# Experts batch by batch inside the router's block, a reordered query group start, and a different q/k split in both layers

## The edit

- Layer 0's projection keeps the whole q and k and their two parts in two buffers instead of one, and GpSimd, not VectorE, subtracts the high part to make the low one.
- In both attentions, at key tile 1 of each query group, TensorE does one maximum and two scores ahead of the first half of the values of tile 0; at the other tiles the order stays.
- Layer 0's attended rows are loaded in the block that follows the attention, four groups first, the others between loads of expert weights.
- The router's counts over earlier tiles come from 31 accumulated matmuls, not from an addition tree on VectorE; batch 0's positions are made ahead of the last group's normalization.
- The experts' block is gone: its work stands in the router's block as 32 items (batch, expert) of 256 slots. All weights are loaded at once, and the items of a batch wait for that batch's scatter alone. Rows and results have a ring of four buffers, and a load of rows follows the scaling of the item four before it.
- Layer 1's q and k are three float32r matmuls on high and low parts in place of one float32 matmul; VectorE makes the low part of h ahead of the routing, and TensorE waits for it ahead of q and k.
- The last stage's scaling and store on GpSimd are written out without a loop.

```diff
 def project_layer0(nc, m, io, ai):
...
-        ln, sp = ln_buffers(ctx, nc, "qkv0", ring=2), split_buffers(ctx, nc, "qkv0")
+        ln = ln_buffers(ctx, nc, "qkv0", ring=2)
...
+        whole, parts = sb("whole", [P, 2, 4, G]), sb("parts", [P, 2, 4, NPART, G], F32R)
+        whole_ready, hi_ready, lo_ready = sem("whole_ready"), sem("hi_ready"), [sem(f"lo_ready{r}") for r in range(2)]
+        stored = [sem(f"stored{r}") for r in range(2)]
+        PAIRS_OF = B * GPB // 2
+        place = lambda i, slot: (2 * i + slot, i // (GPB // 2), i % (GPB // 2) * 2 + slot)
...
-            with sync.Fori(0, GPB) as q:
-                store_values(sync, io, va, v_copied, v_stored, q, 0, q)
-                split_store(sync, io, sp, q, 0, q, paired=True)
-            store_and_load_ahead(sync, io, ai, va, v_copied, v_stored, sp, paired=True)
+            def store_group(i, slot):
+                n, b, q = place(i, slot)
+                store_values(sync, io, va, v_copied, v_stored, n, b, q)
+                for a in range(4):
+                    sync.wait_ge(lo_ready[slot], i * 4 + a + 1)
+                    for part, (dram, row0) in enumerate((((io.q_hi, 0), (io.q_lo, NSHIFT)), ((io.k_hi, 0), (io.k_lo, 0)))[a // 2]):
+                        rows = dram[ds(b, 1)].rearrange("a h c t -> (a h) c t")[:, row0:row0 + HD, ds(q * G, G)]
+                        dst = rows[:, a % 2 * (HD // 2):(a % 2 + 1) * (HD // 2)]
+                        sync.dma_start(dst, parts[:, slot, a, part].bitcast(F32)).then_inc(stored[slot], 16)
...
+                    for slot in range(2):
+                        sync.wait_ge(stored[slot], GPB // 2 * 16 * 4 * NPART)
+                    load_keys(sync, io, ai, ai.k[0], 0, 0)
+                else:
+                    load_queries(sync, io, ai, 0, q - 1)
+            store_shift(sync, io, ai, 0, 0)
             sync.wait_ge(v_stored, B * GPB * 16 * NHG)
-            sync.wait_ge(sp.stored, B * GPB * 16 * 4 * NPART)
+            for slot in range(2):
+                sync.wait_ge(stored[slot], PAIRS_OF * 16 * 4 * NPART)
...
             set_shift_rows(nc, ai.k[0], ai)
+            pool.wait_ge(ai.rows_set, 2)
+            with pool.Fori(0, PAIRS_OF) as i:
+                for slot in range(2):
+                    n = 2 * i + slot
+                    for a in range(4):
+                        pool.wait_ge(hi_ready, n * 4 + a + 1)
+                        nc.gpsimd.tensor_tensor(parts[:, slot, a, 1], whole[:, slot, a], parts[:, slot, a, 0].bitcast(F32),
+                                                ALU.subtract).then_inc(lo_ready[slot], 1)
...
                     for a in range(2):
...
-                        dve.wait_ge(sp.lo_ready, n * 4)
-                        nc.vector.tensor_tensor(sp.whole[:, 2 * a], prod[:, 0], prod[:, 1], ALU.subtract).then_inc(sp.whole_ready, 1)
-                        nc.vector.tensor_tensor(sp.whole[:, 2 * a + 1], prod[:, 2], prod[:, 3], ALU.add).then_inc(sp.whole_ready, 1)
-                    for a in range(4):
-                        split_vector_lo(nc, dve, sp, n, a)
+                        dve.wait_ge(lo_ready[slot], i * 4)
+                        nc.vector.tensor_tensor(whole[:, slot, 2 * a], prod[:, 0], prod[:, 1], ALU.subtract).then_inc(whole_ready, 1)
+                        nc.vector.tensor_tensor(whole[:, slot, 2 * a + 1], prod[:, 2], prod[:, 3], ALU.add).then_inc(whole_ready, 1)
...
+            def split_hi(i, slot, a):
+                act.wait_ge(whole_ready, (2 * i + slot) * 4 + a + 1)
+                act.wait_ge(stored[slot], i * (16 * 4 * NPART))
+                nc.scalar.activation(parts[:, slot, a, 0], whole[:, slot, a], ACT.Copy).then_inc(hi_ready, 1)
...
                     if j > 0:
                         store_result(sync, n - 1, it, j - 1)
                     store_shift(sync, io, ai, n + 1, (j + 1) % NB)
-                    if j > (NG - 1) * GPB:
+                    if last and j > (NG - 1) * GPB:
                         load_result(sync, n - 1, it, j - 1 - (NG - 1) * GPB)
                 store_result(sync, n, it, NB - 1)
-                load_result(sync, n, it, GPB - 1)
-            sync.wait_ge(att_loaded, NIT * GPB * 16)
+                if last:
+                    load_result(sync, n, it, GPB - 1)
+            sync.wait_ge(o_stored, NIT * NB * 16 * HG)
+            if last:
+                sync.wait_ge(att_loaded, NIT * GPB * 16)
...
                         a, b = ahead(0), ahead(1)
-                        values_behind(0)
-                        scores(n, j, u, 2)
-                        scores(n, j, u, 3)
-                        next(a)
-                        next(a)
+                        if u == 1:
+                            next(a)
+                            next(a)
+                            scores(n, j, u, 2)
+                            scores(n, j, u, 3)
+                            values_behind(0)
+                        else:
+                            values_behind(0)
+                            scores(n, j, u, 2)
+                            scores(n, j, u, 3)
+                            next(a)
+                            next(a)
...
-        step, put_ready, rows_put = sem("step"), sem("put_ready"), sem("rows_put")
+        step, put_ready, rows_put = sem("step"), sem("put_ready"), [sem(f"rows_put{b}") for b in range(B)]
+        ITEMS, RING, IT = B * E0, 4, CAP // P
+        rows = sb("rows", [P, RING, IT, D])
...
+        EH = E0 // 2
+        w_gf, w_pr = sb("w_gf", [P, E0, KH, 2 * HID]), sb("w_pr", [P, E0, D])
+        att = sb("att", [P, GPB, TPG, D])
+        att_in, w_in = [sem(f"att_in{r}") for r in range(GPB)], sem("w_in")
+        slot_hT = sb("slot_hT", [P, 2, KH, CAP])
+        act_gate, hid = sb("act_gate", [P, 2, CAP]), sb("hid", [P, 2, CAP])
+        y = sb("y", [P, RING, IT, D])
...
         @block.sync
         def _(sync):
+            def load_rows(b, q):
+                sync.dma_start(att[:, q], io.att_rows[b, q * G:(q + 1) * G].rearrange("(t p) d -> p t d", p=P)).then_inc(att_in[q], 16)
             sync.dma_start(w[:], io.l0_wo).then_inc(loaded, 16)
+            load_rows(0, 0)
             sync.dma_start(w_router[:], io.w_router).then_inc(loaded, 16)
+            for q in range(1, GPB):
+                load_rows(0, q)
+            gate_fc = io.w_gate_fc.rearrange("e p k n -> p e k n")
+            weights = [(w_gf[:, 0:EH], gate_fc[:, 0:EH]), (w_gf[:, EH:E0], gate_fc[:, EH:E0]), (w_pr[:], io.w_proj.rearrange("e p n -> p e n"))]
+            for q in range(GPB):
+                if q < len(weights):
+                    sync.dma_start(*weights[q]).then_inc(w_in, 16)
+                sync.wait_ge(a_turned, q + 1)
+                load_rows(1, q)
+            def load(i):
+                b, e, r = i // E0, i % E0, i % RING
+                if e == 0:
+                    sync.wait_ge(rows_put[b], 16 * 2 * TPB)
+                sync.dma_start(rows[:, r], tiles(io.slot_rows)[e][:, b * IT:(b + 1) * IT]).then_inc(item_loaded[r], 16)
+            for i in range(RING):
+                load(i)
+            for i in range(ITEMS):
+                b, e, r = i // E0, i % E0, i % RING
+                sync.wait_ge(y_scaled, i + 1)
+                sync.dma_start(tiles(io.slot_out)[e][:, b * IT:(b + 1) * IT], y[:, r]).then_inc(item_stored[r], 16)
+                if i + RING < ITEMS:
+                    load(i + RING)
+            for r in range(RING):
+                sync.wait_ge(item_stored[r], 16 * (ITEMS // RING))
...
                             in_=m.z_all[:, b * TPB + t], in_offset=None,
-                            bounds_check=SLOTS - 1, oob_is_err=False).then_inc(rows_put, 16)
-            pool.wait_ge(rows_put, 16 * B * 2 * TPB)
+                            bounds_check=SLOTS - 1, oob_is_err=False).then_inc(rows_put[b], 16)
...
             def count(b):
...
-                hot = m.chosen[:, b].rearrange("p k t e -> p (k t e)")
-                nc.tensor.matmul(aT_ps[:, 0], m.triu_b[:], hot, start=True, stop=True)
-                nc.tensor.matmul(aT_ps[:, 1], ones[:], hot, start=True, stop=True).then_inc(counted, 1)
+                hot = m.chosen[:, b].rearrange("p k t e -> p (k t) e")
+                last = nc.tensor.matmul(aT_ps[:, 0], m.triu_b[:], hot.rearrange("p s e -> p (s e)"), start=True, stop=False, skip_group_check=True)
+                for s in range(S - 1):
+                    last = nc.tensor.matmul(upto_ps[:, s + 1:S], ones[:], hot[:, s:s + 1].broadcast_to([P, S - 1 - s, E0]),
+                                            start=False, stop=(s == S - 2), skip_group_check=True)
+                last.then_inc(counted, 1)
...
+            def turn_item(i):
+                r = i % RING
+                pe.wait_ge(item_loaded[r], 16 * (i // RING + 1))
+                if i >= 2:
+                    pe.wait_ge(shift_ready, (i - 1) * KH)
+                for t in range(IT):
+                    for half in range(KH):
```

(142 more changed lines are left out.)

149 lines of the change are left out of this document (27 added, 122 removed).

## The program it belongs to

```python
h = _layernorm(x) * (1 + ca) + sa
x = x + ga * _L0_attn_ref(h, ...)          # q, k rotated; softmax(q k / 4) v; W_o
h = _layernorm(x) * (1 + cb) + sb
x = x + gb * _L0_ffn_ref(h, ...)
...
# _L0_ffn_ref
cap = int(LOAD * K * max(1, T / E))        # 256
gate_probs = jax.nn.softmax(jnp.einsum('btc,ce->bte', x, w_router), axis=-1)
top_k_probs, positions, indices, expert_inputs = jax.vmap(lambda xb, pb: _dispatch(xb, pb, cap))(x, gate_probs)
gg = jnp.einsum('enc,ech->enh', expert_inputs, w_gate)
h = jnp.einsum('enc,ech->enh', expert_inputs, w_fc)
o = jnp.einsum('enh,ehc->enc', jax.nn.silu(gg) * h, w_proj)
y = jax.vmap(_collect)(expert_outputs, indices, positions, top_k_probs)
...
# _L1_ffn_ref
qkv = (x @ W_qkv + b_qkv).reshape(B, S, 3, H, hd)
attn = jax.nn.softmax(jnp.einsum('bqhd,bkhd->bhqk', q, k) / jnp.sqrt(hd), axis=-1)
gate = jax.nn.softmax(x @ W_gate + b_gate, axis=-1)
expert_out = jnp.einsum('bsd,edf->bsef', x, W_experts) + b_experts
moe_out = jnp.einsum('bsef,bse->bsf', expert_out, combine)
return attn_out + moe_out
```

## The kernel as it stood

| what | value |
|---|---|
| time, median of 3 runs | 3932.07 us (3931.71 to 3938.79) |
| the profiled execution's own time, and its span | 3933.93 us, 3932.2 us |
| granted TensorE clock, mean over the span | 0.941 |
| projection of layer 0, with its first maxima | 47.5 to 246.2 us |
| attention of layer 0 | 246.2 to 1547.2 us |
| rest of its attention, router, scatter | 1547.2 to about 1720 us |
| experts of layer 0 | to 1868.6 us |
| linear attention | to 2229.4 us |
| projection and experts of layer 1, with first maxima | to 2618.7 us |
| attention of layer 1 | to 3932.2 us |
| attention of layer 0: busy us of PE, DVE, ACT | 1261, 1263, 1114 of 1301 |
| scatter (1632 to 1720): busy us of PE, DVE, ACT | 1, 14, 0 of 88 |
| experts: busy us of PE, DVE, ACT | 108, 33, 60 of 149 |
| DMA busy share: projection of layer 0 (47.5 to 178), scatter, experts | 0.69, 0.25, 0.45 |

### One profiled run, no edit

One profiled execution on the slowest core, in us unless ns is written; L12 is line 12 of the kernel. 1 busy time (PEld: TensorE's weight loads), 2 busy tenths in 40 slices (PEclk: granted clock), 3 DMA queues, 4 the chain that ended last, 5 costly groups with the idle time before them and its releaser, 6 DMA issues. The chain is left out here.

```text
span 3932.2 us, 89679 instructions
## 1 busy us (share of the span) xinstructions
PE 3500.2 (89%) x29928; PEld 1572.0 (40%) x29928; DVE 3338.3 (85%) x4434; ACT 2536.7 (65%) x4634; POOL 224.3 (6%) x195
## 2 busy tenths in 40 slices
PE   6789999999999998437688799979999999999997
PEld 4423333333333333414466577723333333333332
DVE  5899999999999997502566587889999999999997
ACT  1248888888888886214222223228888888888886
POOL 1010000000000000330311000000000011000001
PEclk8879999999999998669899899969999999999999
DMA  5722220212202021134100033320212212112021
GB/s 160 184 58 90 37 39 14 41 30 46 37 18 36 14 46 28 38 115 164 51 25 21 31 81 76 88 33 18 37 22 33 38 38 58 27 27 40 15 49 43
DMA packets 274998, 200.87 MB, mean 51 GB/s; under 512 B 203737, under 2 KB 226690, under 8 KB 269452
## 3 DMA queue, kind: packets, MB, share of 16 engines
q1 hardware_dynamic: 263804, 157.91, 19.2%
q0 software_dynamic: 10800, 37.82, 2.7%
HBM read 114.29 MB, written 81.82 MB: 50 GB/s over the span
## 5 line engine op out<-in xcount | busy, mean ns | idle before, releaser
L807 DVE TENSOR_REDUCE att_in_part_max<-att_l_max_ps 128x2 f32<-128x1024 f32 x2048 | 2447.0, 1218 | 52.3 <-PE att_l_max_ps L703 51.5
L786 ACT ACTIVATE att_l_probs<-att_l_s_ps 128x512 f32<-128x512 f32 x4096 | 2222.8, 595 | 347.5 <-PE att_l_s_ps L721 92.0
L735 PE MATMUL att_l_o_ps<-att_l_probs,att_l_v_sb 128*17 128x256 f32 x16384 | 1290.5, 387 | 50.0 <-DVE att_l_o_sb L812 39.2
L735 PEld LDWEIGHTS att_l_o_ps<-att_l_probs,att_l_v_sb 128*17 128x17 f32 x16384 | 273.9, 95 | 791.0 <-ACT att_l_probs L786 405.0
L721 PE MATMUL att_l_s_ps<-att_in_q_sb,att_in_k_sb 50*128 50x512 f32 x2052 | 521.9, 502 | 16.4 <-DVE att_l_o_ps L822 8.5
L721 PE MATMUL att_l_s_ps<-att_in_q_sb,att_l_k_sb 50*128 50x512 f32 x2048 | 511.8, 496 | 0.0
L703 PE MATMUL att_l_max_ps<-att_in_k_sb,att_in_q_sb 50*128 50x512 f32 x2048 | 415.0, 399 | 0.0
L703 PE MATMUL att_l_max_ps<-att_l_k_sb,att_in_q_sb 50*128 50x512 f32 x2048 | 403.8, 389 | 0.2 <-issue 0.2
L721 PEld LDWEIGHTS att_l_s_ps<-att_in_q_sb,att_in_k_sb 50*128 50x128 f32 x2052 | 195.3, 185 | 460.5 <-ACT att_l_probs L786 438.7
L721 PEld LDWEIGHTS att_l_s_ps<-att_in_q_sb,att_l_k_sb 50*128 50x128 f32 x2048 | 190.6, 183 | 434.1 <-ACT att_l_probs L786 434.1
L703 PEld LDWEIGHTS att_l_max_ps<-att_in_k_sb,att_in_q_sb 50*128 50x128 f32 x2048 | 197.6, 189 | 2.1
(11 more groups left out here) (224 smaller groups left out, 2709.3 us busy)
## 6 DMA issues: line engine op xcount, KB each, us to landing
att_in_q_sb<-q_hi SPq DMA_DIRECT2D x280, 64.0 KB
att_in_k_sb<-k_hi SPq DMA_DIRECT2D x40, 256.0 KB, 9.6
att_in_q_sb<-q_lo SPq DMA_DIRECT2D x140, 72.0 KB
att_l_v_sb<-v_rows SPq DMA_DIRECT2D x18, 544.0 KB, 14.7
att_l_k_sb<-k_hi SPq DMA_DIRECT2D x32, 256.0 KB, 9.2
slot_rows<-att_l_zeros POOLq DMA_DIRECT2D x8, 1024.0 KB, 14.0
att_rows<-att_l_o_div SPq DMA_DIRECT2D x256, 32.0 KB, 1.8
att<-att_rows SPq DMA_DIRECT2D x16, 512.0 KB, 3.9
```

What stands on the lines that cost most here:

```text
L735: last = nc.tensor.matmul(o_ps[32 * h:32 * h + AUG, cols], v_sb[:, j // GPB % 2, u, h * AUG:(h + 1) * AUG], probs[:, u % 2, h, cols], star ...
L786: nc.scalar.activation(probs[:, u % 2, h], s_ps[:, (j * EXPS + u * HG + h) % SB], ACT.Exp, scale=float(HD) ** -0.5).then_inc(exp_done, 1)
L807: nc.vector.reduce_max(part_max[:, j % 2, k], max_ps[:, r], AX.X).then_inc(slot_taken, 1)
```

## A guess before measuring

VectorE was taken to set the attentions' pace; other stretches were costed separately. From 3932: experts -64, layer 1 +23, layer 0's projection -19, attentions -22, attended rows' load -2, giving 3848 us, range 3822 to 3885.

## Measured

New time over old: 0.9772, so faster.

| | before | after |
|---|---|---|
| time, median of 4 runs each | 3931.89 us (3931.65 to 3938.79) | 3844.34 us (3841.75 to 3853.51) |
| ratio after / before | | 0.9772, 95% interval 0.9753 to 0.979 |
| profiled span | 3932.2 us | 3841.9 us |
| granted TensorE clock over the span | 0.941 | 0.942 |

What follows compares the result with a forecast made beforehand.

Steps and rivals of the forecast that it cites:

- the layer 1 term: Layer 1's q and k: 5.4 us instead of 7.0, but waiting for the low part; plus 17 and 6, plus 23 us.
- The term of the experts: Router and experts: earlier scatter, items hiding batch 1's scatters, 4.1 us an item, end near 1804 instead of 1869; minus 64 us.
- The term of the attentions: Both attentions: VectorE sets the pace, its 0.36 us idle a query group goes, 60 times; minus 22 us.
- The term of the projection: Layer 0's projection: second part buffer and GpSimd's share take about 2.7 us from each of seven groups; minus 19 us.
- The strongest objection: Items pay landing and TensorE in series, 218 us; layer 0's projection gains nothing, 2.6 MB a group saturating the DMA: 3950 us.

## Afterwards

### Why the prediction was right, and which of its terms were not

The kernel became 2.3% faster, 3844.3 us where 3848 was predicted. That the net came this close is luck, as its errors cancelled: the layer 1 term missed by 28 us to the slow side and linear attention by 2, the other terms together by 36 to the fast side.

**The main cause: the experts start behind the first batch's scatter.** The block of router, scatter and experts went from 321.4 to 249.4 us, 72.0 us, where the whole kernel's net is 90.2. Before, no expert started until all 64 indirect DMAs of both batches were out; now TensorE turns the first rows 5.3 us behind the 32nd, and the other 32 run beside it. When the first item alone was made to wait for both batches' scatters, all else as changed, that block took 288.8 us: 39.4 of the 72.0 us are this overlap, as the prediction's mechanism had it. The rest is read from the trace and was not tested by a run: 7.6 us by a first scatter that comes earlier (predicted: 11), 8.8 by the shorter way from the last scatter to the first turn, 14.6 by the shorter run of the experts behind it.

**The term of the experts was -64; it measured -72.** The first item started as far behind batch 0's scatter as was thought (5 us; measured 5.3), but the first scatter gained 7.6 us and not 11. The run of the experts was the larger miss: an item was priced at 4.1 us, 3.3 of TensorE's work and 0.8 for the reload of its buffer, 131 us for 32. Measured were 3.70 us: 3.09 of work and 0.61 of waiting, as a row load landed in 3.0 us and not 3.5, and as the reload showed at every second item only. From the first item's rows to the end of the block it took 126.7 us, where 1667 to 1804, 137 us, had been forecast.

**The term of layer 1 was +23; it measured +51.** With layer 1's old function and the rest of the change the block was back at 389.3 us, and the kernel at 0.9593 of the time before instead of 0.977. The step that failed: the prediction priced the wait (4 us) less the gain of the passes (1.6 us) and took every matmul at full speed. The trace has a wait of 4.5 to 4.8 us in each of seven groups. In one of them q and k start 6.44 us behind the start of the gate logits instead of 1.70, 4.7 us later; less 1.6 that is 3.1 a group, 22 us, with the 6 that the first group was given some 28. The other 23 us have no instruction of their own: they are TensorE running at a granted clock of 0.50, its lower level of 1.2 GHz, for the 4.0 us behind the wait, with passes 0.43 us apart, and in part again at the experts' start; the loop's mean fell from 0.99 to 0.88. Some 13 of them are in q and k, which took 7.3 us a group where 24 passes 0.23 us apart would take 5.5; the rest is mostly in the experts. So the 1.6 us that the passes should save a group against the 7.0 us before never showed. Behind the same wait float32 matmuls took 8.6 us, so the passes did save 1.3 there, but with them the rest of the group took 31.3 instead of 29.5 us.

This part of the change was a loss as a whole: with layer 1's old function and the rest of the change the kernel was 4.1% faster than before, not 2.3%.

Both the wait and the passes have a part in the lower clock. The 4.6 us wait alone, q and k being float32 again, gave a block of 437.2 us, a clock of 0.93, and, in the first of its groups that can be compared, q and k of 9.11 instead of 7.11 us. The passes almost without a wait (0.79 us) gave 413.2 us and 0.91. What exactly in the passes calls the lower clock was not separated, nor were they run with no wait at all. My first explanation, that the wait is what lowers the clock, fell with that run: with the wait cut to 0.79 us the full clock should have come back. The Trainium skill, "TensorE: Matmul & The Clock Gate", Part 1, has it that the throttled state is the default and that activity releases it. By that a wait should be followed by a slow stretch, and both kernels with the 4.6 us wait show one (clock 0.50 for 4.0 us behind it). With the wait of 0.79 us the passes began at the upper level, and the slow stretch set in about 1 us later, in the middle of back-to-back passes; what called it there is open.

**The term of the attentions was -22; they measured -39.2, for a reason other than the one given.** The prediction said that VectorE sets the pace, and priced the 0.36 us that VectorE idled at a query group's start. But TensorE does: ahead of a group's first values it waited 0.8 us, mostly for the output of the group before to be copied out. In the page before, its idle time there is 50.0 us over both attentions, 39.2 of them put down to that copy, and 0.0 after. Of the 39.2 us that the attentions lost, 3.5 are layer 0's shorter tail (predicted, with the load of the attended rows: 2) and 35.7 the rest. That the whole equals the page's 39.2 is chance: such a block varies by some us from run to run. With the old order put back alone, the waits were there again, and the attentions took 2616.0 us together, against 2567.7 to 2576.7 in the six traces with the new order: 39 to 48 us, some twice the 22 that VectorE's idle time had been priced at. By the medians that kernel lost 33 us. Both engines were busy 97% of layer 0's attention (1261 and 1263 of 1301 us), so a busy share couldn't say which; the total of TensorE's waits, which stood in the page before, comes nearer to what the old order costs.

**The term of the projection was -19; it measured -31.** The mechanism fits the traces (ScalarE waited 60.8 us in all for stores out of the single buffer, and that wait is gone; GpSimd does the subtraction, 2.5 us for two of 128x512), its size per group was off: the period fell from 15.9 to 11.8 us, 4.1 and not 2.7, seven times. The 2.7 was set beside one group in which TensorE stood idle 3.75 us; over the others that idle time went from none to 7.0 us. The strongest objection, that the DMA is saturated there, didn't come true: its share went from 0.69 to 0.84, with 205 GB/s. No run undid this part, and the share of the second buffer and that of GpSimd were not told apart; it rests on the traces.

**Open.** The attention of layer 1 took 1289.8 and 1290.7 us in the runs whose q and k are float32 matmuls, and 1297.0 to 1300.6 us in the four that have the passes and TensorE's new order. In the traces a varying number of its half tiles runs at half clock, 2.13 us instead of 1.22 each, nearly all at the start of a batch, though its code is the same: 1 and 2 in the first two, 5 to 10 in the others. Why, was not found; layer 0's attention varies in a like way, from 1274.6 us with 1 such half tile to 1285.8 with 13 among the kernels that have it in the changed order. What in the router's part brought the first scatter forward by 7.6 us was not separated either.

### What to carry to other kernels

Where a phase of TensorE waits for a long row of indirect DMAs, split it by what each part really needs: 32 of 64 scatters were enough to start, and that alone gave 39 us. When two engines are both 97% busy, the busy share can't say which sets the pace: add up the waits of each that the change removes (here some 49 us of TensorE's against 22 priced for VectorE's), and put that one thing back alone to see which sum the time follows. When a change puts a wait in front of matmuls, price the matmuls behind it too: here 4.6 us of waiting, 3.1 us net a group, came with as much again in lost clock, and a shorter sequence of passes came out no shorter than the float32 matmuls had been without the wait.

### What the runs showed of the hardware

- The same 16 float32 matmuls of q and k took 7.11 us with no wait ahead of them and 8.6 to 9.1 us behind a wait of 4.5 to 4.6 us. The granted clock behind such a wait was 0.50 for 4.0 us, then 1.00.
- Float32r passes of 128x512, each with its weight load, were 0.43 us apart at the granted clock of 0.50 and 0.23 us at 1.00. The Trainium skill, "TensorE: Matmul & The Clock Gate", Part 1, states 426.7 and 215.7 ns for 512 columns at the two levels. This trace agrees with the first and has the second some 6% longer.
- Passes behind a wait of only 0.79 us went to the lower level about 1 us after they began, where float32 matmuls with no wait in that place kept 0.99. That was not expected, and its cause is open.
- 32 indirect scatters of batch 1 beside the experts lengthened the run of 32 items by 2 us. They ran beside the first eight or so only, so that is at most some 0.25 us of each of these.
